# The square root's correction of all 32 batches on VectorE instead of GpSimd

**Profile.** The page is one execution under the profiler, slowest core; times in us unless marked ns, Lnnn a source line. Parts: engine busy times, 40 slices in busy tenths (PEclk is TensorE's granted clock), DMA queues, the critical chain, the costliest instruction groups (busy, mean ns, idle before and its releaser), DMA issues.

```text
span 861.1 us, 18396 instructions
## 1 busy us (share of the span) xinstructions
PE 668.5 (78%) x5073; PEld 549.0 (64%) x5074; DVE 634.8 (74%) x1880; ACT 428.7 (50%) x929; POOL 279.0 (32%) x429
## 2 busy tenths in 40 slices
PE   4777665008885578750599999999999999999993
PEld 3655554003332267640489998998988999899983
DVE  5999875499998869993467777777777777777762
ACT  2777654756877535430344444444444444444440
POOL 4556543256630005777002222222222221222211
PEclk9999986558998776665699999999999999999997
DMA  4656773641041063786301111111111111111000
GB/s 159 196 158 213 179 156 47 178 140 17 15 115 32 0 210 97 247 266 204 89 27 31 51 51 50 49 49 47 46 31 45 49 49 50 51 51 51 29 10 1
DMA packets 74262, 76.08 MB, mean 88 GB/s; under 512 B 25896, under 2 KB 67821, under 8 KB 73966
## 3 DMA queue, kind: packets, MB, share of 16 engines
q1 hardware_dynamic: 64374, 49.74, 21.4%
q0 software_dynamic: 6944, 17.01, 5.7%
q10 hardware_dynamic: 2880, 8.55, 3.2%
HBM read 52.16 MB, written 23.22 MB: 88 GB/s over the span
## 4 chain that ended last, share of the span: by engine, by line
PE 53%; DVE 23%; POOL 9%; issue 6%; DMA 6%; SPq 1%; ACT 1%; DVEq 0%; POOLq 0%; ACTq 0%
PE bank L1317 8%; PE bank L1318 8%; PE bank L1319 8%; PE bank L1336 8%; PE bank L1335 8%; PE bank L1334 8%; POOL sorted_rows L523 7%; DVE work L951 4%; DVE work L875 3%; DMA w_mem<-in_x 3%; POOL work L506 2%; DVE w_mem L807 2%; PE bank L1301 2%; DVE w_mem L740 1%; DMA work<-w_mem 1%
## 5 line engine op out<-in xcount | busy, mean ns | idle before, releaser
L720 ACT ACTIVATE work<-bank,b_s,relu_scale 128x256 f32<-128x256 f32 x312 | 159.0, 559 | 203.0 <-PE bank L1319 198.5
L532 POOL DMA_INDIRECT out<-work x78 | 86.2, 1105 | 356.3 <-DVE work L1157 335.6
L1317 PE MATMUL bank<-work,w_mem 128*128 128x256 f16 x624 | 171.2, 274 | 1.1 <-DVE work L1130 1.1
L1319 PE MATMUL bank<-work,w_mem 128*128 128x256 f16 x624 | 171.1, 274 | 0.0
L1318 PE MATMUL bank<-work,w_mem 128*128 128x256 f16 x624 | 171.1, 274 | 0.0
L1334 PE MATMUL bank<-w_mem 128*128 x624 | 170.1, 273 | 0.0
L1336 PE MATMUL bank<-w_mem 128*128 x624 | 170.1, 273 | 0.0
L1335 PE MATMUL bank<-w_mem 128*128 x624 | 170.1, 273 | 0.0
L1140 DVE CAST w_mem<-work 128x512 f16<-128x512 f32 x156 | 66.3, 425 | 117.4 <-ACT work L720 116.0
L1142 DVE TENSOR_TENSOR w_mem<-work,w_mem 128x512 f16<-128x512 f32 x156 | 108.0, 692 | 5.4
L1235 PE MATMUL bank<-w_mem,diag 128*128 128x512 f32 x128 | 69.9, 629 | 21.0 <-ACT w_mem L621 10.5
(11 more groups left out here) (215 smaller groups left out, 1236.9 us busy)
## 6 DMA issues: line engine op xcount, KB each, us to landing
work<-sorted_rows SPq DMA_DIRECT2D x39, 260.0 KB, 2.7
w_mem<-in_x SPq DMA_DIRECT2D x32, 256.0 KB, 3.2
w_mem<-in_L_ffn_W ACTq DMA_DIRECT2D x8, 1024.0 KB, 6.9
w_mem<-in_L_ffn_W SPq DMA_DIRECT2D x8, 1024.0 KB, 9.3
work<-in_x SPq DMA_DIRECT2D x6, 1024.0 KB, 7.1
w_mem<-in_ctx SPq DMA_DIRECT2D x32, 77.0 KB
b_all<-in_ctx SPq DMA_DIRECT2D x8, 308.0 KB
sorted_rows<-pad_rows SPq DMA_DIRECT2D x9, 260.0 KB, 3.5
```

What stands on the lines that cost most here:

```text
L532: gp.indirect_dma_start(out_rows, bass.IndirectOffsetOnAxis(ap=tile_in[:, q, t, C_ID:C_ID + 1].bitcast(I32), axis=0), y_o[:, q % OUTS, t, ...
L720: last = sc.activation(h_f[:, j, (c % 2) * TR:(c % 2 + 1) * TR], bank[1 + j][:, (c % 2) * TR:(c % 2 + 1) * TR], ACT.Relu, bias=b1_s[:, bas ...
L1317: te.matmul(to, hi, x_hi[:, u, d, :], start=(d == 0), stop=False)
L1319: last = te.matmul(to, lo, x_hi[:, u, d, :], start=False, stop=(d == KD - 1))
```

**Starting point.**

| what | value |
|---|---|
| median of 3 runs | 861.8 us (858.34 to 862.65) |
| profiled execution | 862.98 us, span 861.1 us |
| VectorE busy | 634.8 us (74% of the span) |
| GpSimd busy | 279.0 us (32%) |
| TensorE busy | 668.5 us (78%) |
| granted TensorE clock | 0.893 of full speed, mean |

**Computes.**

```python
def _pairwise_euclidean(a, b):
    aa = jnp.sum(a * a, axis=-1)[:, None]
    bb = jnp.sum(b * b, axis=-1)[None, :]
    ab = a @ b.T
    return jnp.sqrt(jnp.maximum(aa + bb - 2.0 * ab, 0.0))

def _align_one(small, large):            # (77, 256), (256, 256)
    D = _pairwise_euclidean(small, large)
    R = _dtw_cost(D)                     # r = d_ij + min(up, left, diag)
    i_idx, j_idx, valid = _backtrack(R, T_small, T_large)
    contrib = small[i_idx] * valid[:, None].astype(small.dtype)
    return jnp.zeros((T_large, d), dtype=small.dtype).at[j_idx].add(contrib)
...
x = x + _L0_xattn_ref(ctx_1024, _layernorm(x, axis=-1))
x = x + _L0_ffn_ref(_layernorm(x, axis=-1), ...)   # 8 experts, top 1, 256 -> 1024 -> 256
```

**Change tried.** The loop of GpSimd is gone, and so is the part for the last three batches after VectorE's loop. VectorE has three new stages at lag seven, spread over its step. Before it loads the second weights, SyncE waits for the spread as well.

```diff
-LATE = 3
...
             sp.wait_ge(sig["x_logits_done"], B)
+            sp.wait_ge(sig["spread_ready"], 1)
...
-            def residue(i, q):
-                b, r = i * AR + q, q % 4
-                pool.wait_ge(sig["root2_ready"], b + 1)
-                after(pool, sig["dist_ready"], b - 3)
-                gp.tensor_tensor(corr[:, r, :], d2[:, r, :], root2[:, r, :], ALU.subtract).then_inc(sig["missing_ready"], 1)
-                pool.wait_ge(sig["rsq_ready"], b + 1)
-                pool.wait_ge(sig["missing_ready"], b + 1)
-                gp.tensor_tensor(corr[:, r, :], corr[:, r, :], rsq[:, r, :], ALU.mult).then_inc(sig["corr_ready"], 1)
-
-            def finish_dist(i, q):
...
-            pipeline(pool, B - LATE, AR, [(0, residue), (0, finish_dist)], peel=B // AR)
...
-            pipeline(dve, B, AR, [(2, invert), (5, square_dist), (2, newton_product), (1, moments), (2, newton_square),
-                                  (5, inverse_root), (2, newton_apply), (0, statistics),
+            def residue(i, q):
+                b, r = i * AR + q, q % 4
+                dve.wait_ge(sig["root2_ready"], b + 1)
+                ve.tensor_tensor(corr[:, r, :], d2[:, r, :], root2[:, r, :], ALU.subtract).then_inc(sig["missing_ready"], 1)
+
+            def scale_residue(i, q):
+                b, r = i * AR + q, q % 4
+                dve.wait_ge(sig["missing_ready"], b + 1)
+                ve.tensor_tensor(corr[:, r, :], corr[:, r, :], rsq[:, r, :], ALU.mult).then_inc(sig["corr_ready"], 1)
+
+            def finish_dist(i, q):
+                b, r = i * AR + q, q % 4
+                if b - AR < DIRECT:
+                    after(dve, sig[f"dist_stored{r}"], 16 * i)
+                else:
+                    dve.wait_ge(sig[f"direct_stored{r}"], 16 * SEG)
+                dve.wait_ge(sig["corr_ready"], b + 1)
+                ve.tensor_tensor(dist[:, r, :, 1:SW + 1], corr[:, r, :].rearrange("p (k j) -> p k j", k=SEG),
+                                 root[:, r, :].rearrange("p (k j) -> p k j", k=SEG), ALU.add).then_inc(sig["dist_ready"], 1)
+
+            pipeline(dve, B, AR, [(7, residue), (2, invert), (5, square_dist), (2, newton_product), (7, scale_residue), (1, moments), (2, newton_square),
+                                  (5, inverse_root), (2, newton_apply), (7, finish_dist), (0, statistics),
                                   (2, normalise), (2, norm_square), (2, centre_router), (2, small_terms), (2, norm)], peel=B // AR)
...
-            for b in range(B - LATE, B):
-                r = b % 4
...
-                link(ve.tensor_tensor(corr[:, r, :], d2[:, r, :], root2[:, r, :], ALU.subtract))
...
```

More of the change, by code:

```diff
@@ L829, in _ @@
             ve.tensor_scalar(spread[:, :], spread[:, :], 0.25, None, ALU.mult).then_inc(sig["spread_ready"], 1)
-            for b in range(B - LATE, B):
-                r = b % 4
-                dve.wait_ge(sig["root2_ready"], b + 1)
-                dve.wait_ge(sig["dist_ready"], b)
-                link(ve.tensor_tensor(corr[:, r, :], d2[:, r, :], root2[:, r, :], ALU.subtract))
[L836 to L843, removed]
             dve.wait_ge(sig["tables_made"], 1)
```

**Predicted.** The prediction took VectorE to set the pace mid-stage, until waits for input rows take over near 98 us. It summed 861.8 - 1 (loop) - 2.5 (end of the stage) to about 858 us, range 852 to 865.

**Outcome.** About level: a run takes 0.46% less time than it did.

The changed kernel takes 858.4 us (median of 20 runs, 853.58 to 863.03) against 861.9 us before (20 runs). The ratio of the times is 0.9954 with a 95% interval of 0.9938 to 0.9970: faster by some 4 us, between 2.6 and 5.3. The profiled execution took 858.24 us, its span is 856.4 us.

The account below looks back on a forecast made before the run.

Parts of the forecast that it names:

- VectorE sets the pace in the middle of the stage: Batch stage, 60 to 98 us: VectorE is busy 37.69 of 38 us, one step taking 3.88 us.
- GpSimd holds VectorE, 1.30 us a step: VectorE's loop: three tiny 128x2 operations are held 0.42, 0.35 and 0.53 us by GpSimd; this 1.30 us per step goes.
- the added operations cost 0.42 us each, so that the loop is an even trade of about -1 us: VectorE's loop: three added 77x256 operations cost 1.26 us against 1.30 won; net -0.04 us a step.
- the gain per step counts about 25 times: VectorE's loop: each step's change counts about 25 times, until waits for input rows take over near 98 us.
- 2 to 3 us leave the path at the end: Stage end: the last three batches' nine dependent VectorE operations move earlier, taking 2 to 3 us off ahead of the stores.
- The way to slower that was named: VectorE's loop: root waits or 0.45 us operations, only 1.0 us won back; about 868 us; chance 0.20 for slower by over 0.5%.

Follow-up runs that it names:

- the end's part alone: Kernel before, GpSimd still correcting batches 0 to 28, only batches 29 to 31 moved into VectorE's last steps: 860.5 us, ratio 1.0006.

**Why the sum was right while three of its steps were not.**

**What the change does to the time.** The gain comes from VectorE's step in the loop, which fell from 3.88 to 3.56 us: the added operations cost 1.02 us a step there, and 1.34 us went away in which GpSimd's work had held VectorE up. With the loop's part of the change alone (VectorE corrects batches 0 to 28, the last three stay behind the loop) the kernel took 0.9961 of the time before (0.9942 to 0.9980), the whole change 0.9954 (0.9938 to 0.9970), and with the end's part alone 1.0006 (0.9982 to 1.0030), in a run that waited 2.65 us for GpSimd where the whole change does not.

**That VectorE sets the pace in the middle of the stage: right.** It waited for nothing from 30 to 98 us, before or after, and a step took 3.88 us before and 3.56 after.

**That GpSimd holds VectorE, 1.30 us a step: right, in size too.** The step went from 3.88 to 3.56 us with 1.02 us added, so 1.34 us went away. When GpSimd was given three operations per batch on tiles of its own in the changed kernel, back to back, the step grew to 4.16 us and the time by 11.4 us. The Trainium skill says in "SBUF — State Buffer", section "Who interferes with whom", that a VectorE instruction with two inputs in SBUF, or one in a two-port mode, and a GpSimd instruction that reads SBUF exclude each other, the later one blocking until the earlier is done. The trace agrees: the `scalar_tensor_tensor` and `tensor_scalar` operations on SBUF ended within 0.02 us of GpSimd's, while the squared distance, which reads PSUM, took 0.46 us beside GpSimd's operations and 0.46 in the kernel without them.

**That the added operations cost 0.42 us each, so that the loop is an even trade of about -1 us: wrong, the first of three steps that failed.** 0.42 us is how long one lasts; where the next waits for its result, that one starts 0.45 us later. In the loop the three stand between operations that don't need them, and the next starts 0.34 us on; three cost 1.02 us, not 1.26. A step thus gains 0.32 us, not 0.04.

**That the gain per step counts about 25 times: too often.** It came through nearly in full for the 17 steps from batch 5 to 22, 65.4 to 60.6 us. In the next five steps, where the distances are read back into the table while rows and weights are still loading, the kernels took 5.2 and 5.1 us a step, 25.8 and 25.7 us in all. Single traces scatter there: with the end's part alone, whose loop is the old one, the five took 23.6 us. VectorE's waits from 98 to 132 us (total, times, longest), before:

```profile
DVE w_mem L740 <- DMA w_mem<-in_x: 7.3, 4, 2.4
```

and after:

```profile
DVE w_mem L822 <- DMA dist_rows<-w_mem: 4.3, 2, 3.8
DVE w_mem L721 <- DMA w_mem<-in_x: 2.8, 4, 1.1
DVE w_mem L808 <- ACT w_mem L575: 0.6, 1, 0.6
```

The waits for transfers are as long after as before, 7.1 against 7.3 us, and a part of them is new on VectorE: it must now wait itself until the store of an earlier distance has freed the buffer, once for 3.8 us; before, GpSimd did that, and once for 1.6. With the eight loads of the first weights, 1 MB each, issued early and in pairs, the five steps fell to 20.3 and 20.4 us in the old and the new kernel, but earlier steps were held up instead, and the new kernel had no lead left (862.8 against 860.8 us). So in these traces the shorter step paid in one stretch only. That transfers alone forbid more is not shown: of the new kernel's 10.7 us of waits in those earlier steps, 4.5 were for ScalarE's squared root.

**That 2 to 3 us leave the path at the end: wrong.** VectorE's last correction does end 3.7 us earlier, 1.8 of them won behind the last distance. But the table is complete only when SyncE has issued its stores, about 0.8 us each and one behind the other. The chain of waits of the kernel before goes into that queue from batch 30:

```profile
145.52 0.43 DVE w_mem L842
145.95 0.19 SPq L286
146.19 0.78 SPq L286
147.01 0.51 SPq L345
...
150.05 0.79 SPq L286
150.89 10.01 DMA work<-w_mem
```

and that of the kernel after from batch 27 already:

```profile
135.85 0.43 DVE w_mem L822
136.30 0.77 SPq L285
137.12 0.77 SPq L285
...
146.48 0.77 SPq L344
147.31 0.79 SPq L285
148.14 10.07 DMA work<-w_mem
```

From the last squared distance to the start of the last transfer it is 9.3 us before and 8.5 after: 0.9 us of the forecast 2 to 3. With the end's part alone it was 8.4 us, and with the loop's part alone, whose end is the old one, 8.8. The times can't size it as well: the whole change came out 0.0007 of the time below the loop's part alone, an estimate of 0.6 us from the two ratios, which their intervals leave open by some 2 us either way.

**The sum.** 858 us was forecast as 861.8 less 1 in the loop and 2.5 at the end, and 858.4 was measured. The loop brought about 3.4 us (0.9961 of 861.3) and the end 0.9 at most by the traces: the one was put too low and the other too high by some 2 us each, and that the errors cancel is luck. The way to slower that was named, every step longer by 0.35 us, did not come: VectorE waited for the root once in the first batches, 1.75 us, not at all from 30 to 98 us, and four times after that, 4.2 us in all. A step became shorter, as the added operations cost 0.34 us and not 0.45, and the held time was won back whole. Before the stage was over the traces differ by 2.7 us (161.3 to 158.6); the other 2.0 us of the two spans lie behind it, where nothing was changed, and can't be assigned: over the traces of these two kernels and the five variants that rest lasts 698 to 700 us.

**What stays open.** The first five batches took 2.9 us longer after. Part of it is the one wait for the root, which the loop's part alone has too, 1.74 us. TensorE's products took twice as long there for one batch more, 2.01 us instead of 1.08. That goes with the execution rather than with the change: with the end's part alone, whose first steps are the old kernel's, they took 2.01 us too, and with the loop's part alone 1.08. What decides it is open. More buffers for the distances, which might take VectorE's new wait away, were not tried.

**What to carry to other kernels.**

Look for small operations whose duration is several times that of their like and which end together with an operation of GpSimd: their excess is what GpSimd's work costs VectorE, and here it was more than doing that work on VectorE (1.3 us a step against 1.0). Price an added operation by the distance from its start to the next one's in the place where it will stand, not by its duration behind a wait. At the end of a stage, ask which queue issues last before crediting an engine with what it finishes earlier.

**What was not expected of the hardware.**

- A VectorE operation of 77x256 in float32 costs 0.34 us where the next does not need its result and 0.45 where it does (143.18 to 143.63 in the kernel before). The Trainium skill has this in "VectorE: DVE Perf Modes", section "The DRAIN you can't avoid": a next operation that is not held starts before the pipe is empty. The trace agrees, with 0.34 us against a duration of 0.41.
- GpSimd's cost to VectorE depends on how its work is spaced: three operations with gaps held three small operations for 1.3 us a step, three back to back (2.32 us) held two for 0.6.
- Drawing 1 MB loads ahead in pairs moved waits instead of removing them: five steps gained over 5 us, and the 17 steps in front of them lost 5.1 us in the old kernel and 11.4 in the new one.
